# Positive filter taps of a long convolution moved from VectorE to ScalarE products and a GpSimd sum

## What was changed

For a tap of positive shift, ScalarE multiplies the shifted input by the filter column into one of two buffers (`up`, free after the short filter), one slot ahead. GpSimd zeroes an accumulator `y2` once for each channel half and adds the products to it. VectorE keeps the bias, the taps of zero and negative shift, and one addition of `y2` to `y` for each half.

```diff
@@ -381,6 +381,7 @@
         raw = sh.raw[:, :].bitcast(F32)
         uc = raw[:, 0:5 * TOK].rearrange("p (e n) -> p e n", e=5)
         y = sh.w[:, :].rearrange("p (k n) -> p k n", k=KD)
+        y2 = raw[:, 5 * TOK:6 * TOK]
         UC = {3: 0, 5: 1, 2: 0, 4: 2, 0: 3, 1: 4}
 
         wq = sb("wq", [P, KD, D], F32)
@@ -415,6 +416,7 @@
         zeroed, x_loaded, small_loaded = sem("zeroed"), sem("x_loaded"), sem("small_loaded")
         conv_loaded, query_loaded = sem("conv_loaded"), sem("query_loaded")
         v_own = sem("v_own")
+        gate_in, product_ready, side_own, side_used = sem("gate_in"), sem("product_ready"), sem("side_own"), sem("side_used")
         pads_zero = sem("pads_zero")
         up_ps, up_ready, short_done = sem("up_ps"), sem("up_ready"), sem("short_done")
         gated_ready = sem("gated_ready")
@@ -449,6 +451,10 @@
         def shifted(buf, x, lo, hi):
 
             return buf[:, (lo - x) * SP:(hi - x) * SP].rearrange("p (l s) -> p l s", s=SP)[:, :, 0:S]
+
+        def product(m, x):
+
+            return up[:, m % 2, 0:(B - x) * S].rearrange("p (l s) -> p l s", s=S)
 
         def temp():
 
@@ -571,8 +577,26 @@
             pool.memset(up[:, :, :], 0.0).then_inc(pads_zero, 1)
             low_keys(0, 0)
             low_keys(0, 1)
+            def side(s):
+                if s in (TAP, TAP + len(taps)):
+                    n = 0 if s == TAP else 1
+                    pool.wait_ge(gate_in, n + 1)
+                    if n:
+                        pool.wait_ge(side_used, 1)
+                    pool.memset(y2, 0.0).then_inc(side_own, 1)
+                if TAP <= s < GATE:
+                    n, x = divmod(s - TAP, len(taps))
+                    k, x = 1 - n, taps[x]
+                    if x > 0:
+                        m = n * (B - 1) + x
+                        pool.wait_ge(product_ready, m)
+                        pool.wait_ge(side_own, m + n)
+                        side_of = shifted(y2, 0, x, B)
+                        pool.tensor_tensor(side_of, side_of, product(m, x), ALU.add).then_inc(side_own, 1)
+
             for s in range(SLOTS):
                 i, t = divmod(s, NTT)
+                side(s)
                 if s == 4:
                     power(pre, 0, NT, 1)
                 if s == OUT + NT:
@@ -840,6 +864,18 @@
                                    ACT.Identity, bias=env.col("b_in", ORDER[q])).then_inc(up_ready, 1)
                 if TURN <= s < TURN + NT:
                     turned(s - TURN, post)
+                if TAP - 1 <= s < GATE - 1:
+                    n, x = divmod(s - TAP + 1, len(taps))
+                    k, x = 1 - n, taps[x]
+                    if x > 0:
+                        m = n * (B - 1) + x
+                        if x == 1:
+                            act.wait_ge(gate_in, n + 1)
+                            act.wait_ge(short_done, len(ORDER))
+                        if m > 1:
+                            act.wait_ge(side_own, m + n - 1)
+                        act.activation(product(m, x), shifted(uc[:, 2 - k, :], x, x, B), ACT.Copy,
+                                       scale=env.col("filt", k * TAPS + x % TAPS)).then_inc(product_ready, 1)
 
             def turned(t, n):
                 act.wait_ge(n.t_ready, t + 1)
@@ -984,26 +1020,36 @@
                 if s in (SHORT + 6, SHORT + 12):
                     a = 1 if s == SHORT + 6 else 2
                     v.wait_ge(short_done, 2 * a)
-                    own.mark(v.tensor_tensor(uc[:, a, :], uc[:, a, :], uc[:, 0, :], ALU.mult))
+                    v.tensor_tensor(uc[:, a, :], uc[:, a, :], uc[:, 0, :], ALU.mult).then_inc(gate_in, 1)
+                    v.wait_ge(gate_in, a)
                 if SHORT <= s < TAP:
                     short(*divmod(s - SHORT, 3))
                 if s in (TAP, TAP + len(taps)):
                     k = 1 if s == TAP else 0
                     own.settle()
+                    v.wait_ge(gate_in, 2 - k)
                     own.mark(v.tensor_scalar(y[:, k, :], uc[:, 2 - k, :], env.col("conv_bias", k), None, ALU.mult))
                 if TAP <= s < GATE:
                     n, x = divmod(s - TAP, len(taps))
                     k, x = 1 - n, taps[x]
                     lo, hi = max(x, 0), min(B + x, B)
                     own.settle()
-                    own.mark(v.scalar_tensor_tensor(shifted(y[:, k, :], 0, lo, hi), shifted(uc[:, 2 - k, :], x, lo, hi),
-                                                    env.col("filt", k * TAPS + x % TAPS), shifted(y[:, k, :], 0, lo, hi),
-                                                    ALU.mult, ALU.add))
+                    if x <= 0:
+                        own.mark(v.scalar_tensor_tensor(shifted(y[:, k, :], 0, lo, hi), shifted(uc[:, 2 - k, :], x, lo, hi),
+                                                        env.col("filt", k * TAPS + x % TAPS), shifted(y[:, k, :], 0, lo, hi),
+                                                        ALU.mult, ALU.add))
+                if s in (GATE - len(taps), GATE):
+                    n = 2 if s == GATE else 1
+                    k = 2 - n
+                    own.settle()
+                    v.wait_ge(side_own, n * B)
+                    v.tensor_tensor(y[:, k, :], y[:, k, :], y2, ALU.add).then_inc(side_used, 1)
                 if GATE <= s < GATE + KD:
                     k = s - GATE
                     if k == 0:
                         own.settle()
                         v.wait_ge(short_done, len(ORDER))
+                        v.wait_ge(side_used, 2)
                     v.tensor_tensor(y[:, k, :], y[:, k, :], uc[:, 3 + k, :], ALU.mult).then_inc(gated_ready, 1)
                 if OUT <= s < OUT + NT:
                     residual(s - OUT, temp(), post)
```

## The computation

```python
uc = conv(pad(transpose(einsum('lbd,ed->lbe', layernorm(u), W_in) + b_in)), short_w) + short_b
x0, x1, v = split(uc, 3, axis=1)
v = v * x1
vf = rfft(v, 2 * l)
kf = rfft(k, 2 * l)
y = irfft(vf * kf[None], 2 * l)[..., :l] + v * conv_bias[None, :, None]
y = y * x0
y = einsum('bld,ed->ble', transpose(y), W_out)
```

## Where the time went without the edit

| what | value |
|---|---|
| time, median of three | 2315.37 us |
| time of the profiled execution | 2315.87 us |
| span of the profile | 2314.1 us |
| TensorE (PE) busy | 2116.3 us, 91% |
| VectorE (DVE) busy | 1577.4 us, 68% |
| ScalarE (ACT) busy | 1185.2 us, 51% |
| GpSimd (POOL) busy | 1562.5 us, 68% |
| first to last tap on VectorE | 162.9 to 343.4 us |

### One profiled run, no edit

How to read it: one execution, slowest core, us unless ns; L and a number is a source line. 1 busy time by engine, 2 the same in 40 slices (tenths; PEclk the granted TensorE clock), 3 DMA queues, 4 the chain that set the end, 5 groups by cost and what they waited for, 6 DMA issues and landing times. The chain is left out here.

```text
span 2314.1 us, 58083 instructions
## 1 busy us (share of the span) xinstructions
PE 2116.3 (91%) x24318; PEld 1664.4 (72%) x24318; DVE 1577.4 (68%) x3108; ACT 1185.2 (51%) x2120; POOL 1562.5 (68%) x1366
## 2 busy tenths in 40 slices
PE   5888888999879669899999999999999999988997
PEld 3666667777755346688888888888888888854454
DVE  4799988777846695566766666667666676654334
ACT  5767776777621326555555555555555555521111
POOL 5334334332326447799999999999999999972664
PEclk9999999999989688899999999999999999998999
DMA  6454554544432100000000000000000000002431
GB/s 177 119 167 120 169 161 138 145 142 136 112 111 72 55 1 28 34 29 28 29 2 29 28 29 28 29 25 5 29 29 28 29 28 2 29 24 60 141 119 36
DMA packets 91466, 156.15 MB, mean 67 GB/s; under 512 B 14673, under 2 KB 70702, under 8 KB 91206
## 3 DMA queue, kind: packets, MB, share of 16 engines
q1 hardware_dynamic: 85062, 140.14, 19.9%
q0 software_dynamic: 6144, 12.30, 2.2%
HBM read 89.94 MB, written 25.58 MB: 50 GB/s over the span
## 5 line engine op out<-in xcount | busy, mean ns | idle before, releaser
L2333 DVE SCALAR_TENSOR_TENSOR gc_s<-ps,gc_rk,shared_low 128x224 f32<-128x224 f32 x768 | 304.7, 445 | 227.8 <-PE ps L2155 224.1
L544 POOL TENSOR_TENSOR ll_cl<-ll_c,ll_ch 128x1000 bf16<-128x1000 f32 x48 | 107.7, 2243 | 353.7 <-ACT ll_ch L804 353.5
L2076 POOL TENSOR_TENSOR gc_pl<-gc_s 128x896 bf16<-128x896 f32 x192 | 321.7, 1690 | 7.6 <-ACT gc_s L2279 7.5
L2268 ACT ACTIVATE x_chan<-ps,cols 128x512 f32<-128x512 f32 (+1 forms) x192 | 130.0, 677 | 346.0 <-PE ps L2121 345.8
L2172 PE MATMUL ps<-gc_vf,gc_s 128*112 128x129 bf16 x1536 | 285.1, 224 | 0.5 <-POOL gc_pl L2076 0.5
L2133 PE MATMUL ps<-shared_w,shared_raw 128*128 128x128 bf16 x4608 | 283.5, 218 | 0.0
L2172 PE MATMUL ps<-gc_vf,gc_pl 128*112 128x129 bf16 x1536 | 282.8, 221 | 0.0
L2172 PE MATMUL ps<-gc_vl,gc_s 128*112 128x128 bf16 x1536 | 282.2, 218 | 0.0
L2121 PE MATMUL ps<-shared_raw,shared_w 128*128 128x512 bf16 (+1 forms) x1152 | 276.6, 377 | 5.1 <-POOL gc_vf L2060 5.1
L2133 PEld LDWEIGHTS ps<-shared_w,shared_raw 128*128 128x128 bf16 x4608 | 270.6, 96 | 13.4 <-ACT gc_kf L2269 0.4
L2279 ACT ACTIVATE gc_s<-gc_s 128x896 f32<-128x896 f32 x192 | 183.0, 953 | 146.1 <-DVE gc_s L2367 143.1
(11 more groups left out here) (286 smaller groups left out, 5479.5 us busy)
## 6 DMA issues: line engine op xcount, KB each, us to landing
ll_c<-in_ctx_t SPq DMA_DIRECT2D x48, 500.0 KB, 6.6
ll_kk<-ll_kh SPq DMA_DIRECT2D x384, 62.5 KB, 2.4
shared_raw<-ctx_split SPq DMA_DIRECT2D x32, 750.0 KB, 5.6
ll_kk<-ll_kl POOLq DMA_DIRECT2D x192, 62.5 KB, 2.3
ctx_split<-ll_ch SPq DMA_DIRECT2D x48, 250.0 KB, 6.1
ctx_split<-ll_cl SPq DMA_DIRECT2D x48, 250.0 KB, 6.7
e_wtb<-e_rows SPq DMA_DIRECT2D x16, 448.0 KB, 5.1
shared_raw<-e_rows SPq DMA_DIRECT2D x8, 448.0 KB, 5.2
```

Of the source, the lines that this page charges most:

```text
L2076: pool.tensor_tensor(pl[:, h, lo:hi, :], s[:, h, lo:hi, :], high_of(h, lo, hi, 0, QN), ALU.subtract).then_inc(p_ready, 1)
L2333: m = v.scalar_tensor_tensor(s[:, k % 2, t, :].rearrange("p (a q) -> p a q", q=S), ps[:, SC_BANK[j % 2], o:o + QN].rearrange("p (a q) -> p ...
```

## A guess before measuring

VectorE was taken to bound the tap slots (166.9 of 180.5 us). Gains of 0.15 us (half 1) and 0.4 us (half 0) a pair, 15 pairs each, made about 8 us, 7 after additions: 2308 us, range 2299 to 2316.

## Measured

Slower: a run takes 0.67% more time than it did.

The kernel became slower: 2327.93 us (median of five, 2324.45 to 2331.78) against 2311.48 us for the kernel before on the same chip, a ratio of 1.0067 with a 95% interval from 1.0055 to 1.0078, or 13 to 18 us. The profiled execution took 2324.45 us, with a span of 2322.7 us.

A forecast was written before the change was run, and what follows sets the result against it.

The forecast's parts named there:

- VectorE sets the pace: In the 62 tap slots VectorE, busy 166.9 of 180.5 us, was taken as the limit; losing about 18 us leaves 149.
- the 21 us that were removed: VectorE's moved taps in the 62 slots: half of the 44.6 us left after the two zero-shift taps, about 21 us.
- The floor of 161 us for the 62 slots: TensorE's 150.8 us of tap-slot work at its queries' busy share, 184 of 197 us; it would give 19 us.
- Products for half 1 would cost about what they save: In ScalarE's slots with keys, VectorE would wait for about what it saved, leaving 0.15 us a pair of slots.
- The strongest way to the other side: Each product delays ScalarE's next feature by 0.6 us and VectorE waits, losing the gain: 2319 us; slower had chance 0.11.
- GpSimd as a free helper: In the tap slots GpSimd, idle for most of the stretch, would take on about 27 us of additions.
- The two full additions, partly hidden in waits: Two additions on VectorE of about 1.36 us, 2.7 us together, partly hidden in the new waits.

## Review

### Why the prediction was wrong

The forecast was 2308 us, 7 us faster; 2327.9 us were measured, about 16 us slower, an outcome that had been given a chance of 0.11. In this stage every slot carries one tap of the convolution: 31 slots for channel half 1, then 31 for half 0, and then the gate, a multiplication of the result by another tensor.

The main cause is where the moved work of half 1 landed. Its products stood in slots in which ScalarE already has keys, context conversion or token weights to do, with GpSimd's additions right behind them. With nothing changed but the order of the taps in half 1, so that the same products and additions come one slot later and VectorE's remaining taps one slot earlier, the kernel took 2317.8 us (2313.5 for the kernel before, measured beside it), and the 31 slots of half 1 took 91.0 us instead of 100.6 (91.3 before the change). What is left, about 4 us, is about the price of one full-width addition in front of the gate: put alone into the kernel before, it cost 3.5 us (2318.3 against 2314.8).

- **"VectorE sets the pace", so 18 us less work for it brings 8 us.** This is the step that failed. VectorE was busy 93% of the stretch, but the rest of the loop, through TensorE and ScalarE, ran hardly faster. With products and additions cut to one column, so that VectorE had lost 30 taps and the others had gained little, the 62 slots took 185.7 us against 184.5 before, and the kernel 2320.6 us against 2314.8. One full addition is still in these slots and costs about 1.3 us there, so the taps by themselves gave about nothing. In half 0, four slots with wider taps then took 10.79 us with VectorE busy 9.54 us, and four with smaller taps 10.78 us with VectorE busy 8.84 us; TensorE was busy 9.75 us in both. (The two taps of zero shift took 1.15 us each and not 1.27; the 21 us that were removed stand.)
- **The floor of 161 us for the 62 slots**, from TensorE's busy share among the queries, was far too low. Twelve slots of half 0 that include the start of a batch row took 34.4 us with the positive taps moved and 34.5 us before; at that rate 62 slots take an estimated 178 us (62 / 12 * 34.4). By this estimate the possible gain was 6.5 us, not 19, and it lay in the first, widest taps only.
- **Products for half 1 would cost about what they save.** The direction was right, and the size was not: 9.3 us were lost in half 1, and there was nothing to save there (92.1 us with products and additions cut, 91.3 before). The products alone cost 5.3 us (97.4 us with only the additions cut): in a slot with keys and context conversion the step from the keys to the next values on ScalarE grew from 1.50 us, before or with the products elsewhere, to 2.25 us. The strongest way to the other side that was named, products delaying ScalarE's next feature, was of this kind, but its 2319 us put the slowdown at about 4 us, a quarter of what was measured.
- **GpSimd as a free helper.** Its additions took 35.4 us for the 27 that were estimated; at the rate that was quoted, 2.32 us for 1000 columns, their 13440 columns come to 31 us. In half 1 they cost 5.9 us by themselves (98.0 us with only the products cut, 92.1 with both). The path of this is known in part: the first addition held VectorE's bias multiplication for 2.22 us instead of 0.74. That VectorE's taps, which read two SBUF operands, were held as well (2.00 us for a tap of 0.85 us) is real but in good part fell into waits: the taps of half 0 were held for 8.5 us in sum, and its slots took 95.0 us, 3.7 us more than with the additions cut and 1.9 us more than before the change; with the other order of taps those of half 1 were held for 4.3 us at no cost that shows. With only the additions cut, the kernel took 2323.2 us; with only the products cut, 2323.0 us. Neither alone is the cause, and the two losses overlap.
- **The clock, which had no term.** In half 1 the granted clock fell to 0.50 (1.2 GHz) three times after TensorE had idled, and never before the change; with both parts cut it did not fall, with the other order of taps once. In the kernel before with one addition at the gate, whose half 1 has the code of the kernel before, one such fall went with 92.9 us instead of 91.3. At 1.5 us each, an estimate from that one pair of profiles, three falls are 4 to 5 of the 9.3 us. No run separates them from the waits that led to them.
- **The two full additions, partly hidden in waits.** Their length was about right (1.22 us each, 1.36 estimated). But behind the one in front of the gate TensorE had nothing to do from 360 to 363 us and then ran at 1.2 GHz, and four slots took 17.4 us instead of 12.8. With the addition one slot earlier, or the gate let in ahead of GpSimd's split of the context, the time did not fall (2320.3 and 2319.1 us, against 2317.7 and 2317.8 without these edits): that the addition starts this loss is shown by putting it in alone, but which part is the wait and which the clock was not separated.

The right parts were small: the queries kept their pace (182.25 us of TensorE work in 197 us, 183.97 before), and the work that each engine received was estimated within a third.

### What to carry to other kernels

An engine that is busy 93% of a stretch need not set its pace: where one of its operations shrinks along the stretch, look whether the period shrinks with it, and if the last periods are already constant, that constant is the floor. When work moves to an engine that is half idle, look at which step of the pipeline it lands in, since the same products and additions cost 9 us in one order of the taps and nearly nothing in the other. Before VectorE work goes to GpSimd, see which operations stay on VectorE: taps with two SBUF operands and a multiplication by the bias were held here, and features with one operand in PSUM were not. Then look whether a held operation falls into a wait, where it costs little, or leaves TensorE idle.

### What the runs showed of the hardware

- VectorE operations with two SBUF operands and GpSimd additions or subtractions excluded each other here, in most cases in the order of their starts: a gate that started 0.32 us ahead of a split took 1.22 us and the split 2.83 instead of 2.08 us; a gate that started 0.12 us behind one took 3.04 us. A multiplication of one SBUF tensor by a column of scalars was held too (2.22 us for 0.74, started 0.29 us behind an addition of 1.96 us).
- One tap was held longer than its neighbour's record explains: it started at 274.72 us, the addition beside it only at 276.11 us, and it ended 3.97 us after its start although its shape takes 1.02 us. GpSimd was issuing a load at that time; a tap beside another such load (301.14 us) took its usual 0.79 us. This was not resolved.
- The start of a batch row, where TensorE waits for ScalarE's token weights, leaves it idle (about 1.9 us at the first one in the stretch, in either kernel); the granted clock fell to 0.50 behind two of five such starts before the change and four of five after it. It also fell in half 1 after a wait of 2.66 us for VectorE that was no such start. Even in slots that no kernel altered, single starts differed by about 1.2 us between kernels (144 and 145: 7.18 us before, 8.40 us with the additions cut), which is part of the scatter between kernels that differ little.
